# The residual addition of two edge normalisations: from VectorE to GpSimd

### What is the reference?

```python
def _layernorm(x, axis=-1, eps=1e-05):
    m = jnp.mean(x, axis=axis, keepdims=True)
    v = jnp.var(x, axis=axis, keepdims=True)
    return (x - m) / jnp.sqrt(v + eps)

edge_index = jnp.stack([src, dst])
x = _layernorm(x + _L0_gnn_ref(x, edge_index, ...), axis=-1)     # first normalisation
x = _layernorm(x + _L1_gnn_ref(x, edge_index), axis=-1)
x = _layernorm(x + _L2_gnn_ref(x, edge_attr_64, ...), axis=-1)   # third normalisation
x = _layernorm(x + _L3_gnn_ref(x, edge_weight, src, dst, 100000), axis=-1)
```

### What was edited?

GpSimd runs a loop of its own in each of the two stages with the same waits and increments that VectorE had around the addition. VectorE's loop keeps its other stages, with the same lags.

```diff
@@ edge_norm, VectorE's stages
-                stages = [(3, scale), (0, first)]
+                stages = [(3, scale)] + ([(0, first)] if first is not None else [])
@@ GpSimd's program
+            def residual(n, Z, kk, u, c):
+                pool.wait_ge(res_in[u], n * BODIES * 16 + kk * 16 + 16)
+                freed(pool, centred[0], (Q_RES1, Q_RES2)[n] * ECH + c, BACK[u])
+                nc.gpsimd.tensor_tensor(Z3[SLOT[u]][:, :], X[:, cols(kk, u)], DX[:, u, :], ALU.add).then_inc(z_ready, 1)
+                pool.wait_ge(z_ready, Z * ECH + c + 1)
+                pool.sem_inc(res_used, 1)
             barrier(pool, 8)
+            pipeline(pool, BODIES, (0, lambda kk, u, c: residual(0, 0, kk, u, c)))
             table_done(pool, S_L1A)
...
+            pipeline(pool, BODIES, (0, lambda kk, u, c: residual(1, 2, kk, u, c)))
             barrier(pool, 13)
@@ VectorE's program
-            def residual(n, Z, kk, u, c):
-                v.wait_ge(res_in[u], n * BODIES * 16 + kk * 16 + 16)
-                freed(v, centred[0], (Q_RES1, Q_RES2)[n] * ECH + c, BACK[u])
-                tt(Z3[SLOT[u]][:, :], X[:, cols(kk, u)], DX[:, u, :], ALU.add).then_inc(z_ready, 1)
-                v.wait_ge(z_ready, Z * ECH + c + 1)
-                v.sem_inc(res_used, 1)
-            edge_norm("dve", v, Q_RES1, first=lambda kk, u, c: residual(0, 0, kk, u, c),
+            edge_norm("dve", v, Q_RES1,
                       summed=lambda kk, u: sums_dve(v, sums(S_L1A), kk, u, updated=(rows_out, Q_RES1 * ECH)))
...
-            edge_norm("dve", v, Q_RES2, first=lambda kk, u, c: residual(1, 2, kk, u, c),
+            edge_norm("dve", v, Q_RES2,
                       summed=lambda kk, u: sums_dve(v, sums(S_FIN), kk, u, updated=(rows_out, Q_RES2 * ECH)))
```

### What does the profiler show before the change?

The page is one execution under the profiler, slowest core; times in us unless marked ns, Lnnn a source line. Parts: engine busy times, 40 slices in busy tenths (PEclk is TensorE's granted clock), DMA queues, the critical chain, the costliest instruction groups (busy, mean ns, idle before and its releaser), DMA issues.

```text
span 8462.5 us, 123125 instructions
## 1 busy us (share of the span) xinstructions
PE 6596.6 (78%) x22888; PEld 3215.9 (38%) x22888; DVE 4487.6 (53%) x7134; ACT 3047.4 (36%) x6766; POOL 4477.7 (53%) x5110
## 2 busy tenths in 40 slices
PE   5677757752999806999999999998599767766973
PEld 1122323311433303444444444444444443345663
DVE  6723243246543376667667567543766652046662
ACT  0033322321434302444444444433334444335751
POOL 0077738741644203655668767765070577722557
PEclk9899979975999957999999999999799979977985
DMA  0044443215654306445456456433344544344541
GB/s 23 28 133 138 138 114 78 64 33 151 174 157 122 96 16 163 114 127 145 117 127 161 117 130 160 118 93 77 94 109 123 136 128 127 104 128 152 179 136 49
DMA packets 1473256, 968.35 MB, mean 114 GB/s; under 512 B 1043056, under 2 KB 1173856, under 8 KB 1472784
## 3 DMA queue, kind: packets, MB, share of 16 engines
q1 hardware_dynamic: 770216, 554.32, 23.4%
q10 hardware_dynamic: 577370, 277.38, 11.4%
q0 software_dynamic: 125440, 134.09, 8.0%
HBM read 673.95 MB, written 292.73 MB: 114 GB/s over the span
## 4 chain that ended last, share of the span: by engine, by line
PE 50%; issue 16%; POOL 16%; DVE 10%; SPq 2%; ACT 2%; DMA 2%; DVEq 1%; POOLq 1%; ACTq 1%
POOL SCR L406 12%; PE pDH L591 6%; PE pDY L602 6%; PE pY L448 5%; PE pH L439 5%; PE pH L440 4%; PE pGA L421 2%; PE pSC L591 2%; PE pA L356 2%; PE pSE L602 2%; PE pDY L503 2%; PE pSE L503 1%; PE pDH L495 1%; POOL LKR L406 1%; PE pSE L654 1%
## 5 line engine op out<-in xcount | busy, mean ns | idle before, releaser
L406 POOL DMA_INDIRECT SCR<-sums,IST x2744 | 2849.4, 1038 | 1456.0 <-issue 1315.7
L393 POOL COPY IST<-SUMI 128x4 int32 (+1 forms) x784 | 214.3, 273 | 1299.6 <-SPq L238 480.9
L460 ACT ACTIVATE sH<-pH,WED 128x512 f32<-128x512 f32 x588 | 404.0, 687 | 1377.1 <-PE pY L448 1334.3
L610 DVE SCALAR_TENSOR_TENSOR SCR<-pDY,SCR 128x512 f32<-128x512 f32 x560 | 418.2, 747 | 803.3 <-PE pDY L602 797.8
L356 PE MATMUL pA<-IDENT,SA 64*128 64x64 f32 x3528 | 447.8, 256 | 451.8 <-DVE SA L336 256.5
L465 DVE SCALAR_TENSOR_TENSOR X<-pY,WED,X 128x512 f32 (+1 forms) x588 | 439.7, 748 | 679.2 <-PE pY L448 673.1
L597 ACT ACTIVATE sDH<-pDH,SCR 128x512 f32<-128x512 f32 x560 | 384.8, 687 | 919.9 <-PE pDH L591 775.8
L591 PE MATMUL pDH<-SCR 128*128 128x512 f32 x1120 | 638.9, 653 | 85.1 <-DVE SCR L610 34.1
L421 PE MATMUL pGA<-IDENT,SCR 128*128 128x128 f32 x2940 | 483.0, 290 | 265.1 <-DMA SCR<-sums,IST 190.9
L439 PE MATMUL pH<-X,WED 128*128 (+1 forms) x1176 | 632.4, 620 | 40.7 <-ACT sGA L454 39.5
L602 PE MATMUL pDY<-sDH,SCR 128*128 128x512 f32 x1120 | 624.1, 639 | 13.1 <-ACT sDH L597 12.7
(11 more groups left out here) (279 smaller groups left out, 11422.7 us busy)
## 6 DMA issues: line engine op xcount, KB each, us to landing
SCR<-edge_factors SPq DMA_DIRECT2D x980, 128.0 KB
SCR<-dense_and_x_cols SPq DMA_DIRECT2D x394, 256.0 KB, 2.7
dense_and_x_cols<-SCR ACTq DMA_DIRECT2D x392, 256.0 KB, 2.4
sums<-SAT ACTq DMA_DIRECT2D x735, 128.0 KB
SCR<-sums SPq DMA_DIRECT2D x735, 128.0 KB
SCR<-dense_factors SPq DMA_DIRECT2D x396, 128.0 KB
SCR<-sums,IST POOLq DMA_INDIRECT x2744
SK<-keep_row SPq DMA_DIRECT2D x539, 64.0 KB
```

The source lines that it names most:

```text
L406: pool.indirect_dma_start(dest(u, t), None, table, bass.IndirectOffsetOnAxis(IST[:, u, n, t:t + 1], 0)).then_inc(rows_in[u], 16)
L460: nc.scalar.activation(sH[:, :], pH[:, :], ACT.Relu, bias=BE[:, 0:1]).then_inc(eh_relu, 1)
L610: nc.vector.scalar_tensor_tensor(out=COUT[:, h, :] if last else CX[:, h, :], in0=PDY[h][:, :], scalar=CW[:, s, 2 * P + 1:2 * P + 2], in1=C ...
```

### How long did it take before?

| | before |
|---|---|
| median of 3 runs | 8464.84 us (8464.34 to 8470.17) |
| the profiled execution, its span | 8464.36 us, 8462.5 us |
| busy over the span: PE, DVE, ACT, POOL | 78%, 53%, 36%, 53% |
| first normalisation, first residual to last L373 | 5888.9 to 6108.5 us of the span |
| its step in the steady part (L1825 to next L1825 at 5954 and 5959) | 4.50 us |
| third normalisation, its step (L1825 to next at 7600 and 7605) | 5.15 us |
| its step at the end, without L1825 (L722 at 7717 to 7722 to 7726) | 4.19 and 4.03 us |
| POOL in both stages | idle |

### Faster or slower?

The kernel now needs 0.78% less time.

| | before | after |
|---|---|---|
| median of the runs | 8467.51 us (8464.34 to 8472.57) | 8404.98 us (8397.42 to 8408.87) |
| ratio after/before, 95% interval | | 0.9922 [0.9911, 0.9934] |
| the profiled execution, its span | 8464.36, 8462.5 us | 8406.58, 8404.2 us |
| first normalisation, first load of a residual (L944) to last store copy (L373) | 5885.46 to 6108.5: 223.0 us | 5891.99 to 6079.1: 187.1 us |
| third normalisation, first L944 to the start of the last L376 | 7476.15 to 7733.7: 257.6 us | 7444.55 to 7672.3: 227.8 us |

The kernel became faster by 62.5 us. In the two profiled executions the stages lost 35.9 and 29.8 us, which is about what 42 steps of 0.84 and 0.71 us give; the last five scans of a stage have no addition beside them in the kernel before, the last six in the kernel after.

What follows compares the result with a forecast made beforehand. VectorE was taken to set the step in both stages, with a ring just below taking over after the change; 0.55 us less over 49 chunks of two stages, some 54 us, gave 8410 us, range 8365 to 8436.

Steps and rivals of the forecast that it cites:

- What bounds the stage before, VectorE's loop: Both stages: VectorE sets the step, busy about 30 of 40 us, the rest waiting for ScalarE's root and before the scan.
- GpSimd off the path: Both changed stages: GpSimd, idle there, needs 1.27 us per addition and can run two chunks ahead, so sets no step.
- The ring takes over: After the change, scale, centre, square, root, inversion, scale sets the step: about 3.85 us (first normalisation), 4.6 us (third).
- The sizes: Time of scale-to-scale chain: first normalisation about 4.35 us (centring 2.05), 3.45 at full clock; third about 4.8 and 3.7.
- The mix of clocks: TensorE's granted clock, 0.76 in the first stage and 0.59 in the third, weights the steps to 3.85 and 4.6 us.
- a higher clock: Both stages: if denser work lifts TensorE's clock, up to 100 us come off.
- The sum: Both stages: 0.55 us less over 49 chunks of two stages, some 54 us, passed on whole by barriers at both ends.
- GpSimd and VectorE at once: Both stages: GpSimd's 1.27 us additions run beside VectorE's work; the 54 us includes no cost for this.

### Why was the prediction right, and where its steps were not?

The main cause of the gain is the one forecast: the addition and the gap behind it, 1.19 us of a 4.50 us step, left the in-order loop of VectorE, which set the step. With an addition of the same shape put back into VectorE's loop, and GpSimd still doing the real one, the kernel took 8465.0 us, beside 8469.2 before; without it 8405.0, where 8410 had been forecast.

- **What bounds the stage before, VectorE's loop: right.** It took 4.42 us per chunk in the first normalisation and 5.13 in the third (means over 42 steps). The step of before was the same at both levels of TensorE's clock: from addition to addition 5954.27 to 5958.77 and 5958.77 to 5963.27 us, 4.50 us each, with a centring of 2.05 us in the one and of 1.13 in the other:

```profile
5958.77 0.68 DVE L1825 TENSOR_TENSOR ZT<-X,SCR 128x512 f32<-128x512 f32 x1
...
5958.96 1.13 PE L696 MATMUL pDY<-UPPER,CT 128*128 128x128 f32 x8 [0.36 <-issue]
...
5963.27 0.68 DVE L1825 TENSOR_TENSOR CT<-X,SCR 128x512 f32<-128x512 f32 x1
```

- **GpSimd off the path: right but for the meetings,** the times at which its addition ran at once with VectorE's scan or product with a factor. The addition took 1.26 us where nothing met it, in a step of 3.31 us or more. With 16 of 512 columns added the kernel took 8390.1 us and with the addition ordered behind the scan 8389.0: its length alone costs nothing.
- **The ring takes over, with mean steps of 3.85 and 4.6 us: this step failed for the first normalisation and was mis-sized for the third.** The ring is the chain from the scale over the centring, the square, the root and the inversion to the next scale. Measured were 3.58 and 4.42 us, meetings included. Of the 42 steps of the first normalisation, from inversion to inversion, 28 took VectorE's own 3.06 to 3.31 us, six with a long scan 4.04 to 4.29, and only eight, at half clock, 3.96 to 4.18. Of the third's, 21 took VectorE's 4.03 to 4.21 us, six with a meeting 4.79 to 6.05, and fifteen, at half clock, 4.50 to 4.69.
  - The sizes: the ring at half clock, put at 4.35 us, took 4.18 where the centring waits for the scale of its step; the root starts 0.50 us after the square, and the prediction had added the whole 0.60. In other steps the centring goes into a PSUM bank that was free earlier; there the scale isn't in the ring, TensorE's turning of the scan is, and root to root is 4.06 us. At full clock the ring was put at 3.45 us, and a step took 3.31. In the third normalisation 4.8 had been put for half clock.
  - The mix of clocks: it was taken from the kernel before, and a higher clock was named as a possibility but left out of the sum. In the shorter steps the granted clock was 0.87 and 0.74 in place of 0.74 and 0.64. By 3.45 and 4.35 us a mean of 3.85 has 44% of the steps at half clock; it was eight of 42. An estimate from these rows: 44% of the steps at 4.06 us, the others at 3.31, and 0.13 us for the long scans would make 3.77 us, so some 0.2 us of the 0.84 came with the clock. No run held the clock, so this share is not shown.
- **The sum: near, in part by luck.** 0.55 us on each of 98 chunks gave 54 us. The stages show 0.84 and 0.71 us on 42 steps each, 65 us in the profiled pair; the medians differ by 62.5. The steps were shorter than forecast; against that, the last steps of a stage have no addition to lose, and the meetings, which the sum put at nothing, took back 13 to 16 us.
- **GpSimd and VectorE at once, put at nothing in the sum: a small cost.** The scale, with one operand in PSUM, kept 690 to 693 ns and the sum, with one operand, 650 to 687 ns (0.65 to 0.69 us beside an addition, 0.65 to 0.68 us without one). Only the two with both operands in SBUF grew, the scan and the product, and those not in proportion: the scan that came 0.10 us behind an addition waited nearly until its end (2.25 us in place of 1.27). Seven scans in the first stage took over 2 us; in all it cost 13 to 16 us of the gain and never put it in doubt.

The traces show the waiting in both directions: a scan behind an addition took 2.25 us in place of 1.27, and an addition that began 0.26 us into a scan took 2.08 us in place of 1.26. The wait was not for the whole of the first, though: each lost some 0.2 us less than the two overlapped (0.98 of 1.17 us, 0.82 of 1.02).

### What carries over to other kernels?

Where one engine runs a loop in order and sets the step, an operation moved to an idle engine can take its whole start-to-start share off the step, the wait behind it too: read the spacing (1.19 us here) and not the duration (0.68). It did so where VectorE still set the step (4.50 to 3.31 us); over a stage 0.84 and 0.71 us a step were left of it, as another chain set some of the steps. Then ask which of the operations left on VectorE read two tiles from SBUF, as here the scan (1.27 us, at the longest 2.37 beside an addition) and the product (0.68 us, at the longest 1.60), and order GpSimd's work beside the others; one wait for the scan was worth 16 us here. For the new bound, take a ring's hand-offs from start to start, check for each what it really waits for, and expect that the granted clock of TensorE will not stay that of the old step (0.74 became 0.87 here, and 0.64 became 0.74).

### What was not expected of the hardware?

- In the meetings of the kernel after in which one started 0.10 us or more ahead, the second lost the overlap less 0.1 to 0.2 us, and the first at most 0.01 us. A scan at 5957.18 us met an addition that ended at 5958.35, an overlap of 1.17 us, and lost 0.98 us; an addition that began 0.33 us before a scan's end lost 0.13 us, one that began 0.11 us before it nothing. Where both started within 0.03 us, either was the one that waited: the longest scan, 2.37 us, started 0.03 us ahead of the addition that it waited for, and an addition that started with a product, at 7493.68 us, took 1.81 us while the product kept 0.68.
- The tensor scan, with 64 partitions and a bf16 operand, grew beside GpSimd's addition (1.27 to 2.25 us) as the f32 product with 128 partitions did (0.68 to 1.28 us).
- The granted clock rose in both stages, 0.74 to 0.87 and 0.64 to 0.74, as TensorE's groups followed each other more closely (in the windows above 784 matrix multiplications in 219 us, then 772 in 179; 745 in 240, then 777 in 220), to 1.00 between 5930 and 5970 us (188 matrix multiplications in the profile), where it had been 0.76 in the same 40 us of the kernel before (142).
